# The first token group of a gated-layer and attention kernel, laid out anew: x1 made already turned, half of wo transposed in the second group, loads and moves issued elsewhere

## The chip, the cores and the metric

The kernel runs on 1 core of a Trainium2 chip. The metric is the device time of one execution in microseconds (us). The kernel before was run 3 times: 444.74, 445.50 and 445.85 us, median 445.5. One further execution was profiled.

## The reference

The input x has 64 batches of 64 tokens with 512 features. A first layer picks one 64x64 matrix per batch by an index and mixes the 64 tokens with it. A second layer is causal attention with 16 heads of 32, over the 64 tokens of each batch. Both are residual. Everything is float32.

```python
def _L0_cond_ref(x, conditions, weights):            # conditions = itok_B_1_198
    w = weights[conditions]                          # (64, 64, 64)
    return jnp.einsum('bct,bcd->bdt', x, w)
def _L1_cond_ref(h, precision, Wq, Wk, Wv, Wo):      # 16 heads of 32
    q, k, v = proj(h, Wq), proj(h, Wk), proj(h, Wv)  # einsum('bsd,ed->bse') each
    q = q * jnp.minimum(precision, 4.0)[:, None]
    scores = jnp.einsum('bhqd,bhkd->bhqk', q, k) / np.sqrt(32)
    attn = softmax(where(causal, scores, finfo.min), axis=-1)
    out = jnp.einsum('bhqk,bhkd->bhqd', attn, v)     # heads joined again
    return jnp.einsum('bsd,ed->bse', out, Wo)
x = x + _L0_cond_ref(x, itok_B_1_198, L0_cond_weights)      # x: (64, 64, 512) float32
x = x + _L1_cond_ref(x, cond_1[:, None, :], Wq, Wk, Wv, Wo)
```

## The kernel before

Eight batches (512 tokens) make a group, and there are 8 groups (g = 0 to 7). The sum of the first layer and its residual is called x1. It needs one matmul per batch, since the identity is added to the batch's 64x64 matrix in `w_sb` first (`add_eye`). A group needs:

- x1 (`half_layer`, into the four `score` banks), copied to SBUF (`gens`), and x1 transposed with features on partitions (`x1T`). For groups 1 to 7 the transposing is done by VectorE in 32x32 blocks (`turn_x1`) and 16 DMAs (`move_x1T`). For group 0 TensorE transposes it (`transpose_x1_0`).
- q and k projections, four blocks each (`project_T`), v in four (`project_v`), and the output projection (`project_out`). Each product is made of three fp32r matmuls of high and low parts, so every operand is split: ScalarE copies the high part (`x1T_hi`, `weight_high`, `attn_hi`), VectorE subtracts it to get the low part (`x1T_lo`, `weight_low`, `attn_lo`).
- scores (`scores`), mask, row maximum, shift (GpSimd), exp (ScalarE), row sum, normalise (GpSimd), a 32x32 block transpose of the probabilities (`turn_prob`), DMAs that put them in place (`move_prob`), and the products with v (`attend`), in two halves n = 0, 1 of 8 heads.

The order on each engine is written out by hand; semaphores tie the engines. In group 0 (`first_section`) the weights wq, wk and wo also have to be transposed, on TensorE, block by block between the products (`transpose_weight`). The table `FIRST` names the PSUM bank (0 and 1 in `work`, 2 and 3 in `av`) of each product and each transposed weight block of group 0, in the order in which they are filled. wv is turned by VectorE (`turn_wv`) and 16 DMAs (`move_wv`) instead. `attend(0, 1)`, the second half of group 0's attention, runs inside the section of group 1 (`section` with g = 1), as each group's second half runs in the section after it. The start of the program also holds matmuls whose result nobody uses (`warm_up`).

Queues: SyncE (SP) issues most DMAs in order, also the loads of `w_sb` for groups 1 up; group 0's eight matrices are loaded by SP (2, 4), ScalarE (0, 1, 6) and GpSimd (3, 5, 7). In this profile line 372 is every copy of ScalarE, line 200 every load of one 64x64 matrix, line 811 every full q, k or v product, line 824 the first q product in two halves, line 767 a weight transpose, line 774 `half_layer`, line 894 `scores`, line 911 `attend`, line 852 `project_out`.

## Time and profile before

| | us |
|---|---|
| median of 3 runs | 445.5 |
| the profiled execution | 445.32 |
| its span, from the first to the last instruction | 443.6 |
| TensorE (PE) busy | 435.1 (98%) |
| VectorE (DVE) busy | 282.9 (64%) |
| ScalarE (ACT) busy | 129.5 (29%) |
| GpSimd (POOL) busy | 129.9 (29%) |

The profiled execution's own time stands 1.72 us above its span. The 40 slices of the page show PE at 9 tenths or more in all but the first two and the last. The page's chain of work that ended last gives PE 91% of the span and DVE 3%. Busy times are from one execution. A busy share near one says that PE always had something in its pipeline; the short idle times are found in the timeline, where they stand in brackets with what ended them.

### The profile page before, as it was taken

How to read it: one execution, taken by the hardware profiler on the slowest of the kernel's cores; microseconds unless marked ns; L12 is line 12 of the kernel's file. 1: busy time of each engine (PE TensorE's matmuls, PEld its weight loads, DVE VectorE, ACT ScalarE, POOL GpSimd, SP SyncE). 2: the span in 40 equal slices, each digit the busy share in tenths (PEclk: the TensorE clock that was granted, in tenths of full speed). 3: DMA queues.
4: the chain of work that ended last, by engine and by line, in shares of the span. 5: the costliest groups of instructions: out<-in, count | busy, mean ns of one | idle time of the engine just before them, and what ended most of it. 6: DMA issues, size and time to landing. Idle time of an engine off the chain costs nothing.

```text
span 443.6 us, 13487 instructions
## 1 busy us (share of the span) xinstructions
PE 435.1 (98%) x5876; PEld 349.7 (79%) x5876; DVE 282.9 (64%) x354; ACT 129.5 (29%) x207; POOL 129.9 (29%) x80
## 2 busy tenths in 40 slices
PE   7899999999999999999999999999999999999997
PEld 6787776888878888788887888788887788888876
DVE  2739995588537865378635885468844686457742
ACT  2327353134132331324113340313413232123300
POOL 3103450165003630056200670017500463015600
PEclk9999999999999999999999999999999999999999
DMA  6964422433233332414324241243320313200242
GB/s 188 313 184 104 110 47 52 105 79 93 84 85 67 94 117 72 100 41 105 106 50 103 61 114 72 49 108 88 105 79 20 80 39 98 74 3 1 73 121 95
DMA packets 40059, 39.70 MB, mean 89 GB/s; under 512 B 9042, under 2 KB 25794, under 8 KB 40002
## 3 DMA queue, kind: packets, MB, share of 16 engines
q1 hardware_dynamic: 39106, 37.90, 32.4%
q8 instruction: 46, 0.75, 0.7%
q10 hardware_dynamic: 672, 0.84, 0.7%
q0 software_dynamic: 224, 0.12, 0.1%
q14 instruction: 11, 0.09, 0.1%
HBM read 13.66 MB, written 8.39 MB: 50 GB/s over the span
## 4 chain that ended last, share of the span: by engine, by line
PE 91%; DVE 3%; POOL 1%; ACT 1%; DMA 1%; ACTq 1%; issue 1%; DVEq 0%
PE work L811 54%; PE work L852 19%; PE score L894 5%; PE av L911 5%; PE score L774 3%; PE av L811 2%; DMA w_sb<-in_L_cond_weights_dram 1%; POOL prob L339 1%; PE work L824 1%; ACT x L372 1%; DVE rowmax L584 1%; DVE turned_x L552 1%; DVE prob L577 1%; POOL prob L334 0%; DVE wvT_l L525 0%
## 5 line engine op out<-in xcount | busy, mean ns | idle before, releaser
L334 POOL TENSOR_TENSOR prob<-prob,rowmax 128x1024 f32<-128x1024 f32 x32 | 61.4, 1920 | 249.2 <-DVE rowmax L584 249.2
L339 POOL TENSOR_TENSOR prob<-prob,rowinv 128x1024 f32<-128x1024 f32 x32 | 62.9, 1965 | 28.6 <-DVE rowinv L590 28.5
L588 DVE TENSOR_REDUCE rowsum<-prob 128x16 f32<-128x1024 f32 x32 | 39.0, 1218 | 22.6 <-ACT prob L418 22.6
L811 PE MATMUL work<-wvT_h,x1T_l 128*128 128x512 f32 x124 | 49.3, 398 | 0.2 <-DVE wvT_l L525 0.2
L577 DVE TENSOR_TENSOR prob<-score,mask 128x1024 f32<-128x1024 f32 x32 | 38.6, 1210 | 16.4 <-PE score L894 16.4
L372 ACT ACTIVATE KT<-work 128x512 f32<-128x512 f32 x30 | 17.9, 598 | 104.6 <-PE work L811 104.0
L811 PE MATMUL work<-wvT_h,x1T_h 128*128 128x512 f32 x124 | 48.4, 390 | 0.0
L811 PE MATMUL work<-wvT_l,x1T_h 128*128 128x512 f32 x124 | 48.3, 390 | 0.0
L811 PE MATMUL work<-x1T_h,wqT_l 128*128 128x512 f32 x116 | 47.5, 410 | 0.3 <-DVE x1T_l L557 0.3
L811 PE MATMUL work<-x1T_h,wkT_l 128*128 128x512 f32 x120 | 47.0, 392 | 0.0
L811 PE MATMUL work<-x1T_l,wkT_h 128*128 128x512 f32 x120 | 46.7, 389 | 0.0
L811 PE MATMUL work<-x1T_h,wkT_h 128*128 128x512 f32 x120 | 46.7, 389 | 0.0
L418 ACT ACTIVATE prob<-prob 128x1024 f32<-128x1024 f32 x32 | 33.9, 1059 | 43.8 <-POOL prob L334 43.8
L811 PE MATMUL work<-x1T_h,wqT_h 128*128 128x512 f32 x116 | 45.4, 391 | 0.0
L811 PE MATMUL work<-x1T_l,wqT_h 128*128 128x512 f32 x116 | 45.3, 390 | 0.0
L852 PE MATMUL work<-woT_h,attnT_l 128*128 128x512 f32 x112 | 43.7, 390 | 0.0
L852 PE MATMUL work<-woT_l,attnT_h 128*128 128x512 f32 x112 | 43.6, 389 | 0.0
L852 PE MATMUL work<-woT_h,attnT_h 128*128 128x512 f32 x112 | 43.6, 389 | 0.0
L565 DVE TENSOR_TENSOR QT<-work,beta 128x512 f32<-128x512 f32 x30 | 20.6, 688 | 35.6 <-PE work L811 35.5
L596 DVE STREAM_TRANSPOSE probT<-prob 128x1024 f32<-128x1024 f32 x32 | 39.2, 1227 | 6.2 <-PE av L911 5.3
L584 DVE TENSOR_REDUCE rowmax<-prob 128x16 f32<-128x1024 f32 x32 | 38.9, 1217 | 0.8
L603 DVE TENSOR_TENSOR attnT_l<-av,attnT_h 128x512 fp32r<-128x512 f32 x28 | 17.8, 675 | 31.9 <-ACT attnT_h L372 31.9
(124 smaller groups left out, 679.4 us busy)
## 6 DMA issues: line engine op xcount, KB each, us to landing
probT<-probT SPq DMA_DIRECT2D x64, 128.0 KB, 2.3
out_dram<-x SPq DMA_DIRECT2D x31, 256.0 KB, 2.0
...
```

What stands on the lines that cost most here:

```text
L334: nc.gpsimd.tensor_tensor(prob[:, c], prob[:, c], broadcast(rowmax, c), ALU.subtract).then_inc(shifted, 1)
L339: nc.gpsimd.tensor_tensor(prob[:, c], prob[:, c], broadcast(rowinv, c), ALU.mult).then_inc(normed, 1)
L372: return nc.scalar.activation(o, i, ACT.Copy)
L418: nc.scalar.activation(prob[:, c], prob[:, c], ACT.Exp, scale=INV_SQRT).then_inc(exped, 1)
L577: nc.vector.tensor_tensor(prob[:, c].rearrange("q (r p) k -> q r p k", r=R), score[:, :, n * 256:(n + 1) * 256].rearrange("q r (p k) -> q ...
L584: nc.vector.reduce_max(rowmax[:, c, :], prob[:, c], AX_X).then_inc(maxed, 1)
L588: nc.vector.reduce_sum(rowsum[:, c, :], prob[:, c], AX_X).then_inc(summed, 1)
L596: nc.vector.transpose(probT[:, c % 2, 1:3, :].rearrange("q h (s k) -> q h s k", k=B32), prob[:, c].rearrange("q s (h k) -> q h s k", h=2)) ...
L811: last = nc.tensor.matmul(bank, left[a](c), right[b](c), start=(n == 0), stop=(n == 3 * C - 1))
L852: last = nc.tensor.matmul(bank, a[:, c, p * P:(p + 1) * P], w[:, c, :], start=(c == 0 and a is low), stop=(c == C - 1 and w is wT_h["wo"] ...
L894: last = nc.tensor.matmul(score[b2 * HALF:(b2 + 1) * HALF, r, (c % 2 * PAIRS + p) * S:(c % 2 * PAIRS + p + 1) * S], QT[r * HD:(r + 1) * HD ...
L911: last = nc.tensor.matmul(av[r * HD:(r + 1) * HD, b2, (c % 2 * PAIRS + p) * S:(c % 2 * PAIRS + p + 1) * S], V[b2 * HALF:(b2 + 1) * HALF, p ...
```

## The change

In group 0:

- x1 comes out of the matmul already turned: `turned_layer_0` takes x as the stationary operand (64x128) and `w_sb` as the moving one (64 columns), 16 matmuls for each half of the group, straight into four banks. The 16 transposes of x1 and the waits for its copy are gone. x1 itself is still made by `half_layer`, its first half between the two turned ones and its second after the second half of the first q product. The unused matmuls are 10 and 16 of 32x64 instead of 6 and 8 of 128x128.
- SP waits for the matrix of batch 4 before it issues wq block 1, wk, wv and the rest. All eight matrices of group 1 are loaded by GpSimd (before: four by SP).
- VectorE's copies of the causal mask move from the start to a place ahead of `add_eye(1)`. Its second copy of x1 moves behind `q_scale(0)`.
- The DMAs of `move_prob(0, 0)` are issued by ScalarE, ahead of `v_copy(1)`; on SP the 16 DMAs of `move_x1T(1)` follow each other without it.
- wo's blocks 2 and 3 are transposed in the section of group 1 instead of before `v2` and `v3`: block 2 after `k0`, once `attn_lo(0, 0)` and `attn_lo(0, 1)` are done (their banks are the ones that `attend(0, 0)` filled), block 3 after `q1`. Their high and low parts are made there too. `v3` is copied by ScalarE instead of VectorE, and ScalarE splits x1T of group 1 ahead of `exp(0, 3)` instead of behind it.
- The loops over the groups on ScalarE and VectorE are written out (range instead of Fori).

```diff
@@
 FIRST = {"wq0": 0, "wq1": 1, "q0": 0, "wk0": 3, "q1": 2, "wk1": 1, "k0": 0, "wq2": 3, "k1": 2, "wq3": 1, "q2": 0,
-         "wk2": 3, "q3": 2, "wk3": 1, "k2": 0, "k3": 2, "wo0": 3, "v0": 0, "wo1": 1, "v1": 2, "wo2": 3, "v2": 0,
-         "wo3": 2, "v3": 1}
+         "wk2": 3, "q3": 2, "wk3": 1, "k2": 0, "k3": 2, "wo0": 3, "v0": 0, "wo1": 1, "v1": 2, "v2": 0, "v3": 1,
+         "wo2": 2, "wo3": 3}
 STEADY = {f: n % 2 for n, f in enumerate("q0 k0 q1 k1 q2 k2 q3 k3 v0 v1 v2 v3 o0 o1 o2 o3".split())}
...
 W0_SP, W0_ACT, W0_POOL = (2, 4), (0, 1, 6), (3, 5, 7)
-W1_SP, W1_POOL = (0, 1, 2, 3), (4, 5, 6, 7)
@@
+    def x1T_bank_0(p):
+
+        return (av, score)[p // 2][:, p // 2 * 2 + p % 2, :]
+
@@
     x0_loaded = [sem(f"x0_loaded{a}") for a in range(2)]
-    w1_loaded = {b: sem(f"w1_loaded{b}") for b in W1_POOL}
+    w1_loaded = {b: sem(f"w1_loaded{b}") for b in range(GB)}
     wv_turned = sem("wv_turned")
@@
+    def move_prob_on(engine):
+        for b2 in range(2):
+            q0, q1 = b2 * HALF, b2 * HALF + B32
+            engine.dma_start(probT[q0:q0 + B32, :, 2, :], probT[q1:q1 + B32, :, 1, :]).then_inc(probT_moved, 16)
+            engine.dma_start(probT[q0:q0 + B32, :, 0, :], probT[q0:q0 + B32, :, 1, :]).then_inc(probT_moved, 16)
+
@@
             sp.wait_ge(turned, g * C + 2 * n + 2)
-            for b2 in range(2):
-                q0, q1 = b2 * HALF, b2 * HALF + B32
-                sp.dma_start(probT[q0:q0 + B32, :, 2, :], probT[q1:q1 + B32, :, 1, :]).then_inc(probT_moved, 16)
-                sp.dma_start(probT[q0:q0 + B32, :, 0, :], probT[q0:q0 + B32, :, 1, :]).then_inc(probT_moved, 16)
+            move_prob_on(sp)
@@
+
+        sp.wait_ge(w0_loaded[W0_SP[-1]], 16)
         sp.dma_start(raw["wq"][:, 1], w_chunks["wq"][:, 1]).then_inc(wq_loaded[1], 16)
@@
                 load_x(1)
-                load_w(1, W1_SP, [w_loaded] * GB)
                 sp.dma_start(raw["wo"], w_chunks["wo"]).then_inc(raw_loaded["wo"], 16)
...
                 load_x(2)
-                load_w(2, range(1), [w_loaded] * GB)
-                move_x1T(1, range(R - 1))
-                move_prob(0, 0)
-                move_x1T(1, range(R - 1, R))
-                load_w(2, range(1, GB), [w_loaded] * GB)
+                move_x1T(1)
+                load_w(2, range(GB), [w_loaded] * GB)
                 return
@@
         pool.wait_ge(layer_full, 2)
-        for b in W1_POOL:
+        for b in range(GB):
             load_one_w(pool, 1, b, w1_loaded[b])
@@
         def x1T_high_0(p):
-            act.wait_ge(x1_0_full, p + 1)
-            copy(x1T_h[:, :, p * P:(p + 1) * P], av[:, p % 2, :].rearrange("q (c t) -> q c t", c=C)
+            act.wait_ge(x1_0_full, p // 2 + 1)
+            copy(x1T_h[:, :, p * P:(p + 1) * P], x1T_bank_0(p).rearrange("q (c t) -> q c t", c=C)
                  ).then_inc(x1T_high, 1)
@@
-        def x1T_hi(g, c, after=None):
+        def x1T_hi(g, c):
             if c == 0:
-                if after is not None:
-
-                    act.wait_ge(full[after.bank("v3")], after.filled("v3"))
                 act.wait_ge(x1T_moved, g * (16 * R * R))
@@
             weight_high(sec, "wk", 0)
+            x1_copy(0, 0, 2)
             weight_high(sec, "wk", 1)
@@
             weight_high(sec, "wo", 1)
+            act.wait_ge(probT_zero, 1)
+            act.wait_ge(turned, 2)
+            move_prob_on(act)
             v_copy(sec, 1)
-            weight_high(sec, "wo", 2)
             exp(0, 2)
             v_copy(sec, 2)
-            weight_high(sec, "wo", 3)
+            v_copy(sec, 3)
+            for c in range(C):
+                x1T_hi(1, c)
             exp(0, 3)
-            for c in range(C):
-                x1T_hi(1, c, section_first)
...
             k_copy(sec, 0)
+            if g == 1:
+                weight_high(section_first, "wo", 2)
+                weight_high(section_first, "wo", 3)
             k_copy(sec, 1)
@@
         weight_high(section_first, "wq", 0)
-        x1_copy(0, 0, 0)
         x1T_high_0(0)
         x1T_high_0(1)
-        x1_copy(0, 0, 2)
+        x1_copy(0, 0, 0)
         x1T_high_0(2)
...
         first_section(section_first)
-        with act.Fori(1, G - GENS, GENS) as g:
-            for i in range(GENS):
-                section(steady(g + i), (1 + i) % GENS)
+        for g in range(1, G - 1):
+            section(steady(g), g % GENS)
         section(section_last, (G - 1) % GENS)
@@
             nc.vector.tensor_tensor(x1T_l[:, :, p * P:(p + 1) * P],
-                                    av[:, p % 2, :].rearrange("q (c t) -> q c t", c=C),
+                                    x1T_bank_0(p).rearrange("q (c t) -> q c t", c=C),
                                     x1T_h[:, :, p * P:(p + 1) * P].bitcast(F32), ALU.subtract
@@
             if isinstance(g, int) and g == 1:
-                for b in W1_POOL:
+                for b in range(GB):
                     dve.wait_ge(w1_loaded[b], 16)
-            dve.wait_ge(w_loaded, g * (16 * GB) - 16 * len(W1_POOL))
+            else:
+                dve.wait_ge(w_loaded, (g - 1) * (16 * GB))
             nc.vector.tensor_tensor(w_sb[:].rearrange("q a m d -> q (a m) d"),
@@
-        def last_v(sec):
-            dve.wait_ge(full[sec.bank("v3")], sec.filled("v3"))
-            nc.vector.tensor_copy(V[:, 3, :], bank_of(sec, "v3")).then_inc(emptied[sec.bank("v3")], 1)
-
@@
             q_scale(sec, 0)
+            x1_copy_0(3)
             turn_wv(0)
@@
             weight_low(sec, "wq", 3)
+            dve.wait_ge(tri_ready, 1)
+            nc.vector.tensor_copy(mask[0:HALF, :], tri[0:HALF, 0:HALF]).then_inc(mask_ready, 1)
+            nc.vector.tensor_copy(mask[HALF:P, :], tri[HALF:P, HALF:P]).then_inc(mask_ready, 1)
             add_eye(1)
             q_scale(sec, 2)
+            dve.wait_ge(mask_ready, 2)
             mask_scores(0, 0)
@@
             max_rows(0, 3)
-            weight_low(sec, "wo", 2)
             sum_rows(0, 2)
-            weight_low(sec, "wo", 3)
-            last_v(sec)
             for c in range(C):
@@
             attn_lo(g - 1, 1)
-            if not sec.last:
+            if g == 1:
+                weight_low(section_first, "wo", 2)
+            elif not sec.last:
                 add_eye(g + 1)
             q_scale(sec, 1)
+            if g == 1:
+                weight_low(section_first, "wo", 3)
+                add_eye(2)
             attn_lo(g - 1, 2)
@@
         nc.vector.tensor_copy(eye[HALF:P, :], ident[HALF:P, HALF:P]).then_inc(eye_ready, 1)
-        dve.wait_ge(tri_ready, 1)
-        nc.vector.tensor_copy(mask[0:HALF, :], tri[0:HALF, 0:HALF]).then_inc(mask_ready, 1)
-        nc.vector.tensor_copy(mask[HALF:P, :], tri[HALF:P, HALF:P]).then_inc(mask_ready, 1)
         dve.wait_ge(eye_ready, 2)
...
         add_eye_0(1)
+        for p in range(PAIRS):
+            x1T_low_0(p)
         x1_copy_0(1)
-        x1T_low_0(0)
-        x1T_low_0(1)
-        x1_copy_0(3)
-        x1T_low_0(2)
-        x1T_low_0(3)
         weight_low(section_first, "wq", 1)
...
         nc.vector.tensor_scalar(beta[:, :], beta[:, :], BETA_MAX, None, ALU.min).then_inc(beta_ready, 1)
-        dve.wait_ge(mask_ready, 2)
         dve.wait_ge(beta_ready, 1)
         first_section(section_first)
-        with dve.Fori(1, G - GENS, GENS) as g:
-            for i in range(GENS):
-                section(steady(g + i), (1 + i) % GENS)
+        for g in range(1, G - 1):
+            section(steady(g), g % GENS)
         section(section_last, (G - 1) % GENS)
@@
-        def first_layer_0(a):
+        def turned_layer_0(a):
+
...
             pe.wait_ge(x0_loaded[a], 32)
-            half_layer(a)
+            for m in range(2):
+                for c in range(C):
+                    for h in range(2):
+                        last = nc.tensor.matmul(x1T_bank_0(2 * a + h)[:, c * P + m * HALF:c * P + (m + 1) * HALF],
+                                                x_sb[h * HALF:(h + 1) * HALF, a, m, c * P:(c + 1) * P],
+                                                w_sb[h * HALF:(h + 1) * HALF, a, m, :], start=True, stop=True)
+            last.then_inc(x1_0_full, 1)
@@
-
-        def transpose_x1_0(p):
-
-            pe.wait_ge(x1_0_copied if p % 2 else x1_copied, p // 2 + 1)
-            if p >= 2:
-                pe.wait_ge(x1T_low, p - 1)
-            for c in range(C):
-                last = nc.tensor.transpose(av[:, p % 2, c * P:(c + 1) * P], gens[0][:, p, c * P:(c + 1) * P],
-                                           ident[:, :])
-            last.then_inc(x1_0_full, 1)
@@
             transpose_weight(sec, "wq", 1)
+            transpose_weight(sec, "wk", 0)
             first_q(sec, 1)
-            transpose_weight(sec, "wk", 0)
+
+            half_layer(1)
             project_T(sec, "q", 1)
@@
             project_v(sec, 1)
-            transpose_weight(sec, "wo", 2)
             project_v(sec, 2)
-            transpose_weight(sec, "wo", 3)
             project_v(sec, 3)
-            for f in ("wo2", "wo3"):
+            for f in ("wo0", "v1"):
                 pe.wait_ge(emptied[sec.bank(f)], sec.filled(f))
@@
             project_T(sec, "k", 0)
+            if g == 1:
+
+                pe.wait_ge(attn_done, 2)
+                transpose_weight(section_first, "wo", 2)
             project_T(sec, "q", 1)
+            if g == 1:
+                transpose_weight(section_first, "wo", 3)
             project_T(sec, "k", 1)
+            if g == 1:
+                for f in ("wo2", "wo3"):
+                    pe.wait_ge(emptied[section_first.bank(f)], section_first.filled(f))
             attend(g - 1, 1)
@@
             for _ in range(n):
-                nc.tensor.matmul(av[:, 0, 0:P], ident[:, :], ident[:, :], start=True, stop=True)
+                nc.tensor.matmul(av[0:B32, 0, 0:HALF], ident[:, 0:B32], ident[:, 0:HALF], start=True, stop=True)
         pe.wait_ge(ident_ready, 1)
-        warm_up(6)
+        warm_up(10)
         transpose_weight(section_first, "wq", 0)
-        warm_up(8)
-        first_layer_0(0)
-        transpose_x1_0(0)
-        transpose_x1_0(1)
-        first_layer_0(1)
-        transpose_x1_0(2)
-        transpose_x1_0(3)
+        warm_up(16)
+        turned_layer_0(0)
+        half_layer(0)
+        turned_layer_0(1)
         first_section(section_first)
```

TensorE, start of the program, before (`av<-ident 128x128` are the unused matmuls, `av<-ident,x1_0` the transposes of x1):

```order
L996 MATMUL av<-ident 128x128 x5
L767 MATMUL work<-ident,prob 128x128 [waits wq0_loaded]
L767 MATMUL work<-ident,prob 128x128 x3
L996 MATMUL av<-ident 128x128 x8
L774 MATMUL score<-x_sb,w_sb 64x512 [waits x0_loaded0,w_0_ready]
L774 MATMUL score<-x_sb,w_sb 64x512 x3
L800 MATMUL av<-ident,x1_0 128x128 [waits x1_copied]
L800 MATMUL av<-ident,x1_0 128x128 x3
L800 MATMUL av<-ident,x1_0 128x128 [waits x1_0_copied]
L800 MATMUL av<-ident,x1_0 128x128 x3
L774 MATMUL score<-x_sb,w_sb 64x512 [waits x0_loaded1,w_0_ready]
```

and now (`128x64` are the turned matmuls):

```order
L1003 MATMUL av<-ident 32x64 x9
L768 MATMUL work<-ident,prob 128x128 [waits wq0_loaded]
L768 MATMUL work<-ident,prob 128x128 x3
L1003 MATMUL av<-ident 32x64 x16
L787 MATMUL av<-w_sb,x_sb 128x64 [waits x0_loaded0,w_0_ready]
L787 MATMUL av<-w_sb,x_sb 128x64 x15
L775 MATMUL score<-x_sb,w_sb 64x512 x4
L787 MATMUL score<-w_sb,x_sb 128x64 [waits x0_loaded1,w_0_ready]
L787 MATMUL score<-w_sb,x_sb 128x64 x15
L822 MATMUL work<-x1T_h,wqT_l 128x256 [waits x1T_low,emptied0]
```

The eight waits on copied x1 ahead of transposes are gone; what remains are two waits on loads and one on x1T's low part.

TensorE, section of group 1, now: the last matmuls of `k0`, the transposes of wo's block 2, and the first of `q1` (before, the first of `q1` followed the last of `k0` directly):

```order
L809 MATMUL work<-x1T_h,wkT_l 128x512
L809 MATMUL work<-x1T_l,wkT_h 128x512
L809 MATMUL work<-x1T_h,wkT_h 128x512
L768 MATMUL av<-ident,x1_2 128x128 [waits emptied2,attn_done]
L768 MATMUL av<-ident,x1_2 128x128 x3
L809 MATMUL work<-x1T_h,wqT_l 128x512 [waits emptied0]
```

A wait on `attn_done`, which VectorE's `attn_lo` raises, now stands between two products.

VectorE around the boundary of groups 0 and 1, before (`x1T_l` is `x1T_lo(1, c)`, `rowsum` here `sum_rows(0, 2)` and `sum_rows(0, 3)`):

```order
L588 TENSOR_REDUCE rowsum<-prob 128x16 [waits exped]
L590 RECIPROCAL rowinv<-rowsum 128x16 [waits summed]
L501 TENSOR_TENSOR woT_l<-av,woT_h 128x4x128 [waits high_done]
L572 COPY V<-work 128x512 [waits full1]
L557 TENSOR_TENSOR x1T_l<-x1T,x1T_h 128x4x4x32 [waits x1T_high] x4
L588 TENSOR_REDUCE rowsum<-prob 128x16 [waits exped]
```

and now, through `attn_lo(0, 0)` and `attn_lo(0, 1)` (`attnT_l`):

```order
L590 TENSOR_REDUCE rowsum<-prob 128x16 [waits exped]
L592 RECIPROCAL rowinv<-rowsum 128x16 [waits summed]
L563 TENSOR_TENSOR x1T_l<-x1T,x1T_h 128x4x4x32 [waits x1T_high] x4
L590 TENSOR_REDUCE rowsum<-prob 128x16 [waits exped]
L592 RECIPROCAL rowinv<-rowsum 128x16 [waits summed]
L598 STREAM_TRANSPOSE probT<-prob 128x1024 [waits av_full,normed]
L571 TENSOR_TENSOR QT<-work,beta 128x512 [waits full0]
L598 STREAM_TRANSPOSE probT<-prob 128x1024 [waits av_full,normed]
L605 TENSOR_TENSOR attnT_l<-av,attnT_h 128x2x4x64 [waits attn_high] x2
L506 TENSOR_TENSOR woT_l<-av,woT_h 128x4x128 [waits high_done]
```

The low part of a wo block and the copy of v3 have left the row ahead of `x1T_lo`; from `x1T_lo` to `attn_lo(0, 1)` the row is what it was.

## Rows read from the trace of the kernel before

**Rows 1.** Busy us (x instructions) by stage and engine, granted clock, DMA share, GB/s
```profile
0.00:14.07 14.07, 9.67 (x56) 7.31 (x56) 5.02 (x11) 4.47 (x7) 3.82 (x12) 1.00 0.77 230
...
75.00:429.00 354.00, 353.85 (x4972) 284.09 (x4966) 228.95 (x275) 99.54 (x157) 108.31 (x56) 1.00 0.30 77
```

**Rows 2.** Chain that ended last, in order of time: start us, us, what
```profile
12.34 1.06 PE score L774 x8
...
15.17 1.43 PE work L824 x12
16.60 0.44 PE work L767 x4
...
18.90 2.77 PE av L811 x12
```

**Rows 3.** The same chain, 60 to 73 us
```profile
60.52 0.93 DVE x1T_l L557
...
61.58 11.13 PE work L811 x48
```

**Rows 4.** PE timeline: start us, us, engine line op, tile, count
```profile
31.19 1.83 PE L894 MATMUL score<-KT,QT 32*64 32x64 f32 x128
...
50.06 0.47 PE L811 MATMUL av<-wvT_h,x1T_l 128*128 128x512 f32 x1
```

**Rows 5.** The same chain, scores and x1 of later groups
```profile
82.92 1.62 PE score L894 x92
...
127.70 1.88 PE score L774 x16
```

**Rows 6.** Load of w_sb issued by ScalarE at 4.46 us
```profile
DMA to landing us min/median/max: 2.6/2.6/2.6
```

**Rows 7.** Timeline, 7 to 8.7 us, GpSimd and VectorE
```profile
7.08 0.94 POOL L327 MEMSET probT<- 128x1024 f32 x1
7.16 0.91 DVE L724 COPY mask<-tri 64x64 f32<-64x64 f32 x1 [5.12 <-POOL tri L324]
...
8.32 0.29 DVE L535 TENSOR_TENSOR w_sb<-w_sb,eye 128x128 f32<-128x128 f32 x1
```

**Rows 8.** PE timeline, the unused matmuls
```profile
1.66 2.93 PE L996 MATMUL av<-ident 128*128 128x128 f32 x12 [1.66 <-POOL ident L316]
...
5.23 2.67 PE L996 MATMUL av<-ident 128*128 128x128 f32 x16
```

**Rows 9.** The same chain, at 6.33 us
```profile
6.33 4.21 DMA w_sb<-in_L_cond_weights_dram
```

**Rows 10.** VectorE timeline, three of the four turns of wv
```profile
20.41 1.88 DVE L520 STREAM_TRANSPOSE V<-x 128x512 f32<-128x512 f32 x3
```

**Rows 11.** ScalarE timeline, 35 to 40 us
```profile
35.23 2.19 ACT L372 ACTIVATE wvT_h<-attnT_h 128x512 fp32r<-128x512 f32 x4 [0.99 <-DMA attnT_h<-V]
37.46 2.07 ACT L372 ACTIVATE x<-score 128x512 f32<-128x512 f32 x4
```

**Rows 12.** GpSimd's first and last load for group 1, issue
```profile
14.59 0.54 POOL L200 DMA_DIRECT2D w_sb<-in_L_cond_weights_dram  x1 [6.57 <-issue]
...
17.99 0.52 POOL L200 DMA_DIRECT2D w_sb<-in_L_cond_weights_dram  x1 [0.62 <-issue]
```

**Rows 13.** GpSimd timeline
```profile
58.98 1.91 POOL L339 TENSOR_TENSOR prob<-prob,rowinv 128x1024 f32<-128x1024 f32 x1
```

**Rows 14.** VectorE timeline: sum_rows(0, 3), and attn_lo(0, 0) and (0, 1)
```profile
63.17 1.21 DVE L588 TENSOR_REDUCE rowsum<-prob 128x16 f32<-128x1024 f32 x1
...
67.85 1.25 DVE L603 TENSOR_TENSOR attnT_l<-av,attnT_h 128x512 fp32r<-128x512 f32 x2
```

**Rows 15.** Unused matmuls early and late: ns min/median/max, first and last start us
```profile
L996 PE MATMUL av<-ident x5: 421/421/421, 2.5 to 3.3; 128*128 128x128 f32 x5
...
L996 PE MATMUL av<-ident x5: 275/275/275, 7.2 to 7.6; 128*128 128x128 f32 x5
```

**Rows 16.** GpSimd's third load for group 1, issued at 16.85 us
```profile
DMA to landing us min/median/max: 7.0/7.0/7.0
```

## Prediction

> **What bounds the kernel now.** I read the busy times by stage first. From 75 to 429 us PE is busy 353.85 of 354.00 us, while DVE and POOL are not; in the first 14.07 us it is busy only 9.67 us [rows 1]. So time can be won or lost in three ways: PE work added or removed, PE waiting at the start, and PE waiting where the groups 0 and 1 meet. The chain in order of time shows the start as a relay: x1's first layer, copies, transposes, and only at 15.17 us the first q product [rows 2]. It reaches the product q1 at 18.90 us; that is my mark for the start. Between 60 and 62 us it leaves PE for DVE: x1T_lo(1, 0) takes 0.93 us, and PE starts q0 of group 1 behind it at 61.58 [rows 3]. From there to the end PE runs practically without a gap. What is late at 61.58, or stops PE behind it, goes into the result in full.
>
> **The start.** PE's new row is two turned layers of length t, a half layer, q0's first half, two weight transposes, q0's second half, a half layer. With the old rows' durations (half layer 1.06, q0 half 1.43, transposes 0.44 each [rows 2]) that is 2t + 2 x 1.06 + 2 x 1.43 + 2 x 0.44 = 2t + 5.86 us. The waits on x1's copy are gone. What comes in their place, the splits of x1T, is hidden: after a turned layer ACT and DVE need some 2 us for two banks, and PE has a half layer and a turned layer, or 2.3 us of q0 and transposes, to do meanwhile.
>
> The turned layer is in no row. It is 16 fp32 matmuls of 64 rows, 128 stationary and 64 moving columns, over two row halves. A matmul of fp32 shows as two records (64 matmuls, x128 [rows 4]), so 16 records to a row half. x1's layer over four array tiles took 1.06 us with 2 records to a tile [rows 2] and 1.88 with 4 [rows 5]: 0.41 us for each and 0.24 once. 64 moving columns instead of 512 make 0.051 of the 0.41. If the stationary loads hide behind other matmuls, t = 16 x 0.051 + 0.24 = 1.06 us. The scores, on eight tiles with 64 moving and 64 stationary columns, took 1.62 us [rows 5], so (1.62 - 0.24) / 16 = 0.086 a record, 0.035 more than the moving; twice the stationary columns would make that 0.070, and t = 2.2. Neither row is nearer, so I take the middle, 1.6, and keep both ends. (The Trainium skill, TensorE: Matmul & The Clock Gate, section LDWEIGHTS, gives a load as columns / 1.2 in ns, whatever the rows: 107 ns for 128 columns. As an estimate by that page, unhidden, a record costs 0.158 and t = 2.8, and the forecast would be 2.4 us higher. The scores' 0.035 for 64 columns is under its 53 ns, so the trace bears it out only in part.)
>
> When can it begin? Batches 0 to 3 must be loaded. The one issued at 4.46 us landed 2.6 us later, at 7.06 [rows 6]. Before, DVE's mask copy came first: it stood from 7.16 to 8.07 while GpSimd cleared probT from 7.08 to 8.02, where its twin fitted in between 8.07 and 8.32, the start of add_eye_0(0) [rows 7]. The mask copies are moved away, but add_eye_0(0) now becomes ready about 7.25, inside the same GpSimd operation. I take it that it waits likewise: 8.02 + 0.06 + 0.29, PE at 8.37, where it was 8.67. (SBUF — State Buffer, section SBUF: two separate sides, in the Trainium skill, says otherwise: a DVE operation with two SBUF inputs is locked out only by a GpSimd operation that reads SBUF, and clearing reads nothing. By that add_eye_0(0) runs at 7.25 and PE could begin near 7.6. That goes into the second rival.) PE's unused matmuls could end later than that: 28 records in two batches before [rows 8], now 52 with half the moving columns. At half the old spacing they end near 7.6, with the scores' extra 0.035 on each near 9.0.
>
> So q1 begins at 8.37 + 3.2 + 5.86 = 17.43 us, 1.47 earlier. Holding back the large loads lets the batches of the second half land sooner than the 4.21 us of one issued at 6.33 [rows 9]. That is worth nothing here, since PE comes to the second turned layer only at 8.37 + 1.6 + 1.06 = 11.0, after 10.54 plus the 0.29 of adding the identity. Nor does it cost: the loads start some 0.7 us later and are needed more than that after they landed.
>
> **On the way through group 0.** Not all of 1.47 arrives. DVE now copies x1's last part after q_scale(0), directly ahead of turn_wv. It is at that copy at 17.43 + 0.06, and 0.6 for it and 3.1 for the four turns and a weight_low (1.88 for three turns, so 0.63 each) make 21.2, against 20.41 + 1.88 = 22.29 before [rows 10]: 1.1 earlier. wv's 16 moves follow, then ACT's four splits of wv, which ended at 37.42, 0.04 before ACT copied the new x1 at 37.46 [rows 11]. That path gains 1.1, so the start is worth about 1.17 us (0.30 lost) when DVE goes on.
>
> Three edits I cost at nothing. ACT's four prob moves hold v_copy(1) back by at most their issue, 4 x 0.54 us by GpSimd's rate [rows 12]; v1 ends near 52.8 [rows 4], and its bank is needed only at attend(0, 0), some 6 us later. x1T's moves in one piece land 2.6 us earlier, but the split waits for v3, not for them. The written-out loops change nothing where PE is never idle.
>
> **Where the groups meet.** PE saves the two wo transposes, 0.88 us, ahead of attend(0, 0), and reaches v3's end at 50.06 + 3 x 2.76 = 58.34 [rows 4] in old times. (Old times: those of the trace, before the start's gain is taken off.) v3 is copied by 59.1, x1T_hi(1, 0) done at 59.7. But GpSimd normalises from 58.98 to 60.89 [rows 13], and x1T_lo, whose two inputs are in SBUF, took 0.93 us at 60.52 [rows 3], where the other three took (63.17 - 61.45) / 3 = 0.57 each [rows 14]: it stood until GpSimd was done. It will again, so it ends at 61.45 as before, and q0 starts at 61.58. The 0.88 us saved turn into PE waiting.
>
> Then the new wait. q0 and k0 take 11.13 / 2 = 5.56 us [rows 3], so PE stands before wo's block 2 at 67.14. attn_lo(0, 1) ended at 67.85 + 1.25 = 69.10 [rows 14]. Between x1T_lo and it DVE's row is unchanged; exp(0, 3), now behind the four splits of x1T, ends near 59.1 + 2.2 + 1.1 = 62.4 (four splits of wv took 2.19 [rows 11]), still before the row sum that needs it at 63.17 [rows 14]. So PE waits 69.10 - 67.14 = 1.96 us where it waited for nothing. Behind it in PE's row are block 2's transposes (0.44), q1, block 3's (0.44), k1 and attend(0, 1). The latter's prob moves are in place by then, and the high and low parts of both blocks are ready within the 2.8 us of a product. q1 to the end of the program is late by 1.96 + 0.88 = 2.84 us in old times.
>
> **The sum.** 445.32 (the profiled execution) - 1.17 + 1.96 + 0.88 = 446.99, say 447.0 us. The profiled execution stands 0.18 below the median of the runs, 445.5.
>
> **Rivals.**
> 1. *The start gains more and pays for the wait.* With t = 1.06 and PE beginning at 7.6 us, q1 comes at 7.6 + 2.12 + 5.86 = 15.6, 3.3 earlier, 3.0 after wv's path: 445.32 - 3.0 + 2.84 = 445.2. With only one of the two, 446.0 to 446.2. For it: the loads of stationary columns hid entirely in x1's layer. Against: the mask copy's 0.91 us, and the scores' extra 0.035.
> 2. *Faster: no lock.* x1T_lo(1, 0) runs at 59.7, before GpSimd takes its input, or in a gap of it. Then q0 starts at 60.5, 1.0 us earlier, all of DVE's row behind it too. With rival 1's start this makes 444.1 or less, with mine 446.0. It decides only if the start is worth 3 us. Against it is the 0.93 us of [rows 3].
> 3. *PE stays at the lower rate longer.* The same unused matmul took 421 ns early and 275 ns later [rows 15], although the granted clock reads 1.00 throughout [rows 1]; the step came between 3.3 and 7.2 us, after PE had been busy since 1.66 [rows 8], and looks like one from the lower to the upper of the clock's two levels, 1.2 and 2.4 GHz. The new unused matmuls fill a quarter of the array's columns. If the step comes only after the first turned layer, that layer takes 1.4 us more and the rest of the unused matmuls, at twice 0.06 for about 15 records, 0.9: about 449.
> 4. *Group 1's matrices land late.* GpSimd now issues eight, each 1.13 us after the other (14.59 to 17.99 for four [rows 12]), and begins after the second half layer, at 17.43: the last goes out at 17.43 + 1.2 + 7 x 1.13 = 26.5. The latest of the old four took 7.0 us to land [rows 16]. At 2.6 us it is there at 29.1, in time; at 7.0 at 33.5, while the mask, queued behind add_eye(1), has its scores at 31.9. That delays x1 of group 1 and all of DVE by up to 2.7 us: 449.5. The old four were under way while wq, wk, wv and wo were loading; at 26 us little else is, so the short landing is the likelier.
>
> **How the numbers follow.** My forecast, 446.4 to 447.9, has 0.44; rival 1 has 0.28, rival 2 0.08, rival 3 0.10, rival 4 0.10. A measurement of this kernel can tell 0.3% (1.34 us) from no change: below 444.16 is faster, above 446.84 slower. Of my own case 0.31 lie above 446.84 and 0.13 below; of rival 1 0.05 are faster, the rest the same; of rival 2 0.06 faster. That makes 0.11 faster, 0.38 the same, 0.51 slower. For the range: at the low end rival 1's 445.2 less a little, 444.9; at the high end t = 2.2 with a start at 9.0 gives 9.0 + 4.4 + 5.86 = 19.3, no gain, and 448.2, and part of rivals 3 and 4, 448.9.
>
> **What would show it.** In the new trace: q1's first matmul of group 0 near 17.4 us, each turned layer 1.6 us; add_eye_0(0) standing beside GpSimd's clearing; x1T_lo(1, 0) ending when GpSimd's normalising ends, with PE idle about 1.2 us before q0; and above all PE idle about 2 us before the transposes of wo's block 2, released by attn_lo. If that last wait is under 1 us, the forecast is wrong in its main term; if q1 of group 0 comes before 16 us, in its second.

## The result and the profile after: 448.2 us against 445.1 us

The changed kernel took 448.17 us (median of 5 runs, 446.97 to 450.59), the kernel before in the same comparison 445.13 us (5 runs, 444.74 to 445.85). The ratio is 1.0073, 95% interval 1.005 to 1.0095, so it is slower by 0.7%. The forecast was 447.0 us in a range of 444.9 to 448.9. The profiled execution took 446.97 us with a span of 445.2, 1.65 us more than the profiled execution before. The five runs of the changed kernel fall into three at a mean granted clock of 1.00 (446.97, 447.61, 448.17) and two below it (449.23 at 0.996, 450.59 at 0.992).

| profiled execution, us | before | after |
|---|---|---|
| time / span | 445.32 / 443.6 | 446.97 / 445.2 |
| PE busy | 435.1 | 435.2 |
| q1 of group 0 | 18.90 | 18.03 |
| first v0 matmul | 44.97 | 46.01 |
| q0 of group 1 | 61.58 | 62.67 |
| attend(0, 1) | 72.72 | 76.67 |
| q2 of group 1 | 77.22 | 79.96 |
| last attend | 427.77 | 429.92 |

The lower rows of the table are starts on TensorE, in us from the start of each span. The busy times of the changed kernel by stage, in the columns of [rows 1]:

```profile
0.00:14.07 14.07, 11.42 (x137) 9.74 (x138) 3.20 (x8) 4.70 (x8) 3.82 (x12) 1.00 0.76 218
14.07:75.00 60.93, 56.15 (x643) 43.95 (x643) 45.22 (x63) 22.98 (x40) 19.76 (x16) 1.00 0.52 131
75.00:429.00 354.00, 354.00 (x4981) 284.33 (x4980) 228.83 (x276) 100.51 (x159) 108.37 (x56) 1.00 0.30 76
```

Behind 75 us TensorE is busy throughout, as before. The loss is in the middle row: 60.93 - 56.15 = 4.78 us of idle TensorE. Four waits hold 4.61 of it. Three of them in the timeline of the changed kernel (start, duration, and in brackets the idle time before and what ended it):

```profile
36.39 1.95 PE L775 MATMUL score<-x_sb,w_sb 64*64 64x512 f32 x16 [0.86 <-DVE prob L579]
...
62.45 0.30 PE L909 MATMUL av<-probT,V 64*32 64x64 f32 x2 [1.44 <-issue]
...
70.04 0.65 PE L768 MATMUL av<-ident,x 128*128 128x128 f32 x4 [1.59 <-DVE attnT_l L605]
```

The fourth is 0.72 us ahead of v0 (before: 0.21). The last row is the wait that the forecast put at 1.96 us. The 1.44 us stand ahead of the last two records of attend(0, 0), and the profile names no releaser for them. They end 0.12 us behind x1T_lo(1, 0), which is done at 62.33 and for which q0 of group 1 waits right behind. That the one caused the other is not shown: in c_lock and c_comb below, the same kind of idle time outlasts x1T_lo(1, 0) by 0.6 us and more.

The start of the changed kernel, in TensorE's timeline:

```profile
7.50 2.00 PE L787 MATMUL av<-w_sb,x_sb 64*128 64x64 f32 x32 [0.48 <-DVE w_sb L540]
9.44 1.09 PE L775 MATMUL score<-x_sb,w_sb 64*64 64x512 f32 x8
11.04 2.00 PE L787 MATMUL score<-w_sb,x_sb 64*128 64x64 f32 x32 [0.51 <-DVE w_sb L540]
```

A turned layer takes 2.00 us, and the second one waits for its matrices. GpSimd's clearing and VectorE's addition beside it, for [rows 7]:

```profile
7.09 0.94 POOL L331 MEMSET probT<- 128x1024 f32 x1
7.16 0.29 DVE L540 TENSOR_TENSOR w_sb<-w_sb,eye 128x128 f32<-128x128 f32 x1 [5.11 <-DMA w_sb<-in_L_cond_weights_dram]
```

Adding the identity, with two inputs in SBUF, ran inside the clearing and took its usual 0.29 us. GpSimd, ScalarE and VectorE where the groups meet, against [rows 3, 13, 14]:

```profile
59.88 1.90 POOL L343 TENSOR_TENSOR prob<-prob,rowinv 128x1024 f32<-128x1024 f32 x1
60.06 2.18 ACT L376 ACTIVATE x1T_h<-x1T 128x512 fp32r<-128x512 f32 x4
60.72 3.42 DVE L563 TENSOR_TENSOR x1T_l<-x1T,x1T_h 128x512 fp32r<-128x512 f32 x4 [1.14 <-ACT x1T_h L376]
```

The four subtracts began at 60.72, inside GpSimd's normalise (59.88 to 61.78). The first took 1.61 us, the others 0.68. Before, the normalise had begun 0.90 us earlier [rows 13] and the first took 0.93 [rows 3].

Two more places of the chain of work that ended last, for the stretch behind 75 us. In the kernel before (start, duration, what):

```profile
74.13 1.86 PE score L774 x11
75.99 0.15 issue
76.14 1.08 PE score L774 x5
...
429.18 0.64 issue
```

and first_layer(2) in the changed kernel:

```profile
78.09 1.88 PE score L775 x16
```

The same layer took 3.09 us before (74.13 to 77.22) and 1.88 now.

### The profile page after: what moved, and what is told of

It reads as the page before. It is cut to its first block, busy times and chain, and to the rows that moved or that the text cites. A ratio compares the mean times of both kernels' runs of the same rounds, so it can differ in the third digit from the quotient of the medians.

```text
span 445.2 us, 13420 instructions
## 1 busy us (share of the span) xinstructions
PE 435.2 (98%) x5948; PEld 349.4 (78%) x5948; DVE 282.2 (63%) x353; ACT 129.3 (29%) x208; POOL 131.9 (30%) x84
## 4 chain that ended last, share of the span: by engine, by line
PE 85%; DVE 4%; SPq 2%; POOL 2%; DMA 2%; issue 1%; ACT 1%; ACTq 1%; DVEq 0%; POOLq 0%
PE work L809 52%; PE work L850 19%; PE score L892 5%; PE av L909 5%; PE score L775 3%; SPq L236 2%; POOL prob L343 2%; DMA w_sb<-in_L_cond_weights_dram 1%; DMA attnT_h<-V 1%; PE work L822 1%; DVE probT L598 1%; DVE rowmax L586 1%; DVE V L525 1%; DVE turned_x L558 1%; DVE prob L579 1%
```

## The experiments

All were timed in three sets, each beside the kernel before and on the same chip as it. Before measured 445.29, 445.45 and 445.38 us in them. The changed kernel was not timed again, so a difference from it goes by the two ratios to before. The question in all of them is which part of the change loses the 3 us: the wait on attn_lo, the later loads, the unused matmuls, or the lock on x1T_lo.

### What undoes one part

**wo's blocks 2 and 3 back in group 0** (u_wo):

```diff
-                transpose_weight(section_first, "wo", 2)      # section of group 1
-                transpose_weight(section_first, "wo", 3)
+                transpose_weight(sec, "wo", 2)                # behind project_v(sec, 1)
+                transpose_weight(sec, "wo", 3)                # behind project_v(sec, 2)
```

> The changed kernel with one part undone: wo's blocks 2 and 3 are transposed and split in group 0 again, before v2 and v3. Theory (the new wait costs): PE starts q0 of group 1 at about 62.7 us as in the changed kernel, because x1T_lo sets it, and then runs q0 to k1 without a wait, so that attend(0, 1) starts near 73.8 us instead of 76.7; the execution is 2 to 2.8 us shorter than the changed kernel, about 445 us, equal to the kernel before. Rival (what was lost was lost before 62 us, in the first group): attend(0, 1) comes at about the same time, and the time stays at 447 to 448 us.

Measured: 445.24 us, ratio 1.0007 [0.9984, 1.003]. Undoing this one part gives back 2.9 us, all of the loss; the intervals of the two ratios do not meet. In its profile q0 of group 1 starts at 62.10 and nothing waits behind it until attend(0, 1). What remains is no faster than before, although q1 of group 0 comes earlier: with the loads as the change has them, the new start brings nothing that lasts.

**The same part alone on the kernel before** (s_wo): the same edit the other way, and the loops written out.

> The kernel before, with one part of the change alone: wo's blocks 2 and 3 transposed in the section of group 1 (and, for that, their splits there and the group loops written out); the start, the loads and the probability moves stay as before. Theory A (the wait on attn_lo is the whole loss): q0 of group 1 stays near 61.6 us, TensorE stands idle 1.9 us ahead of wo's block 2, released by attnT_l, attend(0, 1) comes near 75.5 instead of 72.72; the kernel before lost 1.2 and 0.64 us in two stalls with no releaser behind that point, and they go, so the profiled execution ends 1.0 to 1.9 us later, 446.3 to 447.2 us, and the median may be higher where executions read a mean granted clock under 1. Theory B (the loss of the changed kernel needs the later loads and wv moves too): below 445.9.

Measured: 449.43 us, ratio 1.0084 [1.006, 1.0108], so 4.0 us over before; its profiled execution, at a granted clock of 1.00 throughout, 447.96. Its two waits on TensorE, in its timeline:

```profile
62.04 0.47 PE L813 MATMUL work<-x1T_h,wqT_l 128*128 128x512 f32 x1 [1.71 <-DVE x1T_l L557]
...
69.61 0.66 PE L769 MATMUL av<-ident,x 128*128 128x128 f32 x4 [1.86 <-DVE attnT_l L603]
```

The second is the new wait by itself, 1.86 us where 1.96 were forecast. The first is the forecast's other term, saved transposes that turn into waiting for x1T_lo (0.30 us of idle before, now 1.71), but not by the lock that the forecast named: here the first subtract began at 61.20, as GpSimd's normalise ended (59.37 to 61.27), and took 0.69 us. It waited for ScalarE's split, which began at 60.54 behind exp(0, 3). A part of this kernel's loss is also older than its edit. SP's queue at the start is that of the kernel before, and yet the 16 moves of wv took longer in this execution:

```profile
22.41 12.10 SPq L227 DMA_DIRECT2D attnT_h<-V  x16
```

Before it was 22.31 and 10.64 us. v0 began at 45.50, behind 0.73 us of idle, 0.53 us later than before. The profiled execution lost 2.64 us, near the 2.84 of the forecast for this part, but with that 0.53 in it and with most of the first stall of the kernel before gone (first_layer(2) took 2.03 us in place of 3.09). Of the six runs the two at a mean granted clock of 1.00 took 447.15 and 447.96 us, the four at 0.996 or 0.992 took 448.88 to 450.55. The profiled execution was expected at 446.3 to 447.2. The expected end of the second stall was wrong too: this kernel still has it, 1.03 us ahead of 432.39.

**The old unused matmuls** (u_warm):

```diff
-    nc.tensor.matmul(av[0:B32, 0, 0:HALF], ident[:, 0:B32], ident[:, 0:HALF], ...)   # 10 and 16
+    nc.tensor.matmul(av[:, 0, 0:P], ident[:, :], ident[:, :], ...)                  # 6 and 8
```

> The changed kernel with the unused matmuls of before (6 and 8 of 128x128 instead of 10 and 16 of 32x64). Two of the five executions of the changed kernel had a mean TensorE clock of 0.996 and 0.992 and were 1.9 and 3.3 us longer than the others. Theory (the small unused matmuls sometimes do not raise the clock in time): all executions here have a mean clock of 1.000 and lie within 1 us, median 447.0 to 447.6. Rival (the clock's dips are chance and come in any kernel): dips here too. In the profile the turned layer should begin within 0.3 us of 7.5 us either way.

Measured: 448.70 us, ratio 1.0074 [1.0049, 1.01]: as slow as the changed kernel, so the small unused matmuls are not what makes it slow, and a lowered clock comes without them too: five of these six runs had a mean of 0.992 to 0.996. This profiled execution (450.75 us) shows one close up. TensorE at first_layer(1):

```profile
38.55 3.09 PE L775 MATMUL score<-x_sb,w_sb 64*64 64x512 f32 x16 [3.01 <-DVE prob L579]
```

and by stretch: us, PE busy (x), granted clock, DMA share, GB/s:

```profile
36.00:40.00 4.00, 1.46 (x12) 0.90 0.02 4
40.00:44.00 4.00, 4.00 (x19) 0.67 0.17 51
44.00:72.00 28.00, 25.10 (x355) 1.00 0.40 94
72.00:76.00 4.00, 3.70 (x13) 0.67 0.58 131
76.00:80.00 4.00, 4.00 (x19) 0.90 0.00 0
```

Two stretches at a lower clock, each behind a wait: 3.01 us of idle before 38.55, and 1.88 us ahead of wo's block 2 at 72.30. first_layer(1) took 3.09 us in place of 1.95. In slices of 1 us the clock reads 0.50 at its lowest, the lower of the two levels (1.2 against 2.4 GHz).

### What follows from the later loads

**GpSimd loads the first four matrices of group 1 as soon as the first half layer frees their place** (u_w1):

```diff
-            pool.wait_ge(layer_full, 2)
             for b in range(GB):
+                pool.wait_ge(layer_full, b // 4 + 1)
                 load_one_w(pool, 1, b, w1_loaded[b])
```

> The changed kernel, but GpSimd loads the first four matrices of group 1 as soon as the first half layer has read its half (at 10.5 us), and only the other four after the second half layer (18 us). Theory 1 (the wv moves are the bound after 30 us): PE no longer idles 0.86 us before first_layer(1), but ScalarE copies x1 at 38.5 us as before, since its splits of wv end then; the time changes by less than 0.4 us. Theory 2 (the late matrices are the bound): everything from 36 us on comes 0.9 us earlier, and the time falls by 0.9 us to about 446.2.

Measured: 447.56 us, ratio 1.0051 [1.0027, 1.0075]. The point estimate is 0.6 us under the changed kernel, and the intervals overlap. The trace is clearer. VectorE's add_eye(1) in the changed kernel:

```profile
32.95 0.42 DVE L549 TENSOR_TENSOR w_sb<-w_sb,eye 128x256 f32<-128x256 f32 x1 [3.44 <-DMA w_sb<-in_L_cond_weights_dram]
```

The same row with the early loads:

```profile
29.77 0.43 DVE L549 TENSOR_TENSOR w_sb<-w_sb,eye 128x256 f32<-128x256 f32 x1 [0.22 <-DMA w_sb<-in_L_cond_weights_dram]
```

The 0.86 us ahead of first_layer(1) is gone, and q0 of group 1 begins at 61.87 instead of 62.67. v0 gains only 0.61 us of it (45.40), as TensorE then waits 0.49 and 0.70 us for what stands behind wv's moves, which took 12.58 us. So rival 4 of the prediction was real at about a third of the size it gave (up to 2.7 us).

**The load of wo behind the moves of wv** (u_woload in the changed kernel, s_woload in the kernel before):

```diff
-                    sp.dma_start(raw["wo"], w_chunks["wo"]).then_inc(raw_loaded["wo"], 16)
                     move_wv()
+                    sp.dma_start(raw["wo"], w_chunks["wo"]).then_inc(raw_loaded["wo"], 16)
```

> The changed kernel, but SyncE issues the load of wo after the 16 wv moves instead of ahead of them. Theory (the wo load of 1 MB and the x load hold up the wv moves, whose issue took 13.24 us instead of 10.64): issue of the 16 moves takes 10.6 to 11.5 us from 21.1 us, the splits of wv start at 34.5 us instead of 36.44, and the time falls by 0.2 us at least, up to 1.0 us if the late matrices of group 1 do not hold. Rival (the eight loads by GpSimd, not wo, slow the moves): the moves take 13 us again and the time stays.

Measured: 446.74 us, ratio 1.0023 [1.0004, 1.0042]. In its profile (mean clock 0.996, late by some 2.5 us from the start on) the 16 moves took 11.20 us.

> The kernel before with the load of wo issued behind the 16 moves of wv instead of ahead of them, nothing else. Theory A (SP's issue of the moves is what sets wv's splits and v0): the moves' issues begin 1 us earlier, wvT_h starts at 34 to 34.6 instead of 35.23, and the 0.21 us of idle at v0 goes, little else: median 444.9 to 445.5, no difference. Theory B (the gain of the combined version comes from here and not from the start): median 444.6 or less.

Measured: 445.16 us, ratio 0.9981 [0.9955, 1.0007], no difference that can be measured. In the kernel before the 16 moves took 10.44 us instead of 10.64 and wvT_h came at 35.03 instead of 35.23; the 0.21 us of idle at v0 stayed, against the expectation. In the changed kernel it helps (446.74 against 448.17, and the intervals do not meet). There the moves' issue took:

```profile
21.77 13.24 SPq L236 DMA_DIRECT2D attnT_h<-V  x16
```

Why it took 13.24 us and not 10.64 is not shown. The load of wo and GpSimd's eight loads were under way at the same time, but the same 16 moves also took 12.10 us in s_wo, with the queue of the kernel before, and 12.20 in c_best below, with the load of wo behind them: single executions differ by as much as the edit is worth.

**The new start alone** (s_start): the kernel before with the turned layers, the small unused matmuls and the later copies. ScalarE also copies v3 and splits x1T earlier, as in the changed kernel, and the loops are written out.

```diff
 W0_SP, W0_ACT, W0_POOL = (2, 4), (0, 1, 6), (3, 5, 7)
+W1_SP, W1_POOL = (0, 1, 2, 3), (4, 5, 6, 7)
...
-            sp.wait_ge(w0_loaded[W0_SP[-1]], 16)
...
                 load_x(1)
+                load_w(1, W1_SP, [w_loaded] * GB)
```

> The kernel before with the new start alone: the turned layers, the small unused matmuls, the later mask copies and x1 copies. The wo blocks, the loads of group 1, the queue of SP at the start and the probability moves are those of the kernel before; ScalarE still copies v3 and splits x1T ahead of exp(0, 3). Theory A (the start is worth 0.87 us at q1 and keeps less on the way): first_layer(1) has no idle time ahead of it, as group 1's matrices land as before; v0 near 44.3 to 44.6, q0 of group 1 at 60.9 to 61.3; median 444.3 to 445.0. Rival (the start is eaten by the moves of wv, which set v0, and by GpSimd's normalise, which sets q0): q0 of group 1 at 61.5 or later, median 445.1 to 445.6.

Measured: 449.77 us, ratio 1.0088 [1.0054, 1.0122]: neither the theory nor the rival. The largest wait on another engine in all these traces stands in its timeline, on SP's queue and TensorE:

```profile
20.29 2.60 SPq L225 DMA_DIRECT2D x_sb<-in_x_dram  x4
...
23.65 4.27 SPq L204 DMA_DIRECT2D w_sb<-in_L_cond_weights_dram  x4
...
27.97 1.48 SPq L279 DMA_DIRECT2D x<-in_L_cond_Wo_dram  x1
29.49 11.31 SPq L237 DMA_DIRECT2D attnT_h<-V  x16
...
47.61 0.60 PE L805 MATMUL av<-x1T_h,wkT_l 128*128 128x512 f32 x1 [4.74 <-DVE wkT_l L506]
```

SP's row for group 1 begins when both half layers are done. In the kernel before the second one ended at 12.34 + 1.06 = 13.40 us [rows 2]; the new order puts it behind q0, and it ends at 18.0 us in the changed kernel and at 20.2 here (where the granted clock was also at 0.50 from 14 to 17 us). With four matrices still in SP's row, wv's moves are issued at 29.49 instead of 22.31, ScalarE stands before wvT_h until 42.22 with the split of wk's block 3 behind it, and TensorE is idle for 4.74 us. So giving all eight loads to GpSimd is not an extra of the change: with the old loads, and without the hold-back, the new start is 4.4 us slower than the kernel before.

**No hold-back** (c_nohold): the combined version c_best below, without SP's wait on the matrix of batch 4.

```diff
-            sp.wait_ge(w0_loaded[W0_SP[-1]], 16)
```

> The combined version (wo blocks in group 0, early loads of group 1, load of wo behind the moves) without SP's wait on the matrix of batch 4, so that the large loads are issued at once. Theory A (holding back buys nothing): the second turned layer starts within 0.4 us of the 11.12 of the combined version, median 444.0 to 444.6. Rival (the large loads delay the matrices of batches 4 to 7): turned layer 1 begins at 12 us or later, idle time over 1 us ahead of it, median 445.0 or more, and more executions with a mean granted clock under 1.

Measured: 444.76 us, ratio 0.9992 [0.9961, 1.0023]. The second turned layer of this kernel:

```profile
12.13 2.00 PE L782 MATMUL score<-w_sb,x_sb 64*128 64x64 f32 x32 [0.94 <-DVE w_sb L538]
```

and of c_best, with the hold-back:

```profile
11.12 2.00 PE L783 MATMUL score<-w_sb,x_sb 64*128 64x64 f32 x32 [0.36 <-DVE w_sb L539]
```

It begins 1.0 us later without the wait (0.4 of it stood already at the first one, 8.17 against 7.74), and the granted clock reads 0.82 at 12 to 16 us and 0.76 at 16 to 20. Four of its 12 runs had a mean clock under 1.00, one of 12 with the hold-back, though in another set, in which before had fewer too. The medians differ by 0.5 us, which the intervals do not tell apart. What the hold-back is worth stays open. Of the nine traces with it, the second turned layer begins between 10.87 and 11.12 in six, but at 12.08, 12.41 and 12.44 in u_woload, c_late and c_lock; without it, at 12.13 here and at 11.68 in s_start. So two executions that differ by 1.0 us do not show that the edit makes the difference.

### What repairs the meeting of the groups

**Block 2 behind q1** (c_late):

```diff
                 project_T(sec, "k", 0)
-                if g == 1:
-                    pe.wait_ge(attn_done, 2)
-                    transpose_weight(section_first, "wo", 2)
                 project_T(sec, "q", 1)
                 if g == 1:
+                    pe.wait_ge(attn_done, 2)
+                    transpose_weight(section_first, "wo", 2)
                     transpose_weight(section_first, "wo", 3)
```

> The changed kernel with wo's block 2 transposed after q1 instead of ahead of it, beside block 3, so that TensorE does q1 while VectorE is at attn_lo. Theory A (the loss is the wait): no idle time of TensorE ahead of block 2; q0, k0 and q1 end 8.4 us after q0 begins, near 71.1, behind attn_lo(0, 1) at 70.0; attend(0, 1) comes 1.6 us earlier than in the changed kernel, near 75.1, and all behind it, so the profiled execution reads 445.4; and with the stall gone fewer executions show a lowered clock, so the median is below 446.2. Rival (k1 or attend(0, 1) then waits for the splits of both blocks, made one after the other behind attn_lo): TensorE idles 0.6 us or more ahead of attend(0, 1), and less than 1 us is won: 446.0 or more.

Measured: 445.37 us, ratio 1.0002 [0.9989, 1.0016]. Moving four transposes behind one product gives back 2.8 us, as much as taking both blocks out of the section. TensorE goes through them without a wait:

```profile
74.87 1.03 PE L768 MATMUL av<-ident,x 128*128 128x128 f32 x8
```

(This profiled execution was late from the start on, by 1.87 us of idle ahead of its second turned layer and a granted clock of 0.50 from 13 to 19 us, so its times are read as differences only.) The rival, a wait for the splits ahead of attend(0, 1), did not come.

**GpSimd's normalise behind x1T_lo** (c_lock), on top of that:

```diff
+                    if isinstance(g, int) and g == 0 and c == 2:
+                        pool.wait_ge(x1T_low, 2 * C)
                     normalise(g, c)
```

> The kernel of the run before in this set (block 2 after q1), and GpSimd's normalise of part 2 of group 0 waits until x1T_lo(1, 3) is done. Theory A (x1T_lo(1, 0) stood in the way of GpSimd's two-input pass over SBUF): its first subtract takes 0.68 us instead of 1.61, and q0 of group 1 begins 0.9 us earlier than in the changed kernel, near 61.7. GpSimd's normalise then begins near 63.4 instead of 59.9, its result is there at 65.3 and turn_prob(0, 2) 0.1 us later or not at all; attn_lo(0, 1) ends at 70.0 to 70.8, and TensorE reaches block 2 at 70.1: 0.2 to 0.9 us of idle there, so 0 to 0.7 us net. Rival (the 1.61 us are no lock, the instruction waited for something else): the first subtract stays above 1.3 us.

Measured: 445.33 us, ratio 1.0001 [0.9976, 1.0026]. VectorE's four subtracts in c_late:

```profile
64.88 3.40 DVE L563 TENSOR_TENSOR x1T_l<-x1T,x1T_h 128x512 fp32r<-128x512 f32 x4 [1.16 <-ACT x1T_h L376]
```

and in c_lock:

```profile
67.14 2.50 DVE L565 TENSOR_TENSOR x1T_l<-x1T,x1T_h 128x512 fp32r<-128x512 f32 x4 [1.31 <-ACT x1T_h L378]
```

0.90 us less with no GpSimd pass beside them. The first of the four took 1.60 us in c_late and 0.68 in c_lock: the lock is shown. c_comb below, with the same edit and a granted clock of 1.00 throughout, agrees:

```profile
59.55 2.49 DVE L565 TENSOR_TENSOR x1T_l<-x1T,x1T_h 128x512 fp32r<-128x512 f32 x4 [1.05 <-ACT x1T_h L378]
```

But q0 of group 1 hardly gains by it, where 0.9 us were expected. From the first matmul of attend(0, 0) to that of q0 it is 3.21 us in the changed kernel, 3.00 in c_late, 2.80 in c_lock and 2.90 in c_comb. In c_lock x1T_lo(1, 0) is done at 67.82, and TensorE stays idle until 68.46 all the same, for 1.11 us with no releaser named, and begins q0 at 68.69. So the lock was worth 0.1 to 0.4 us of TensorE's time here, and what makes the rest of that idle time stays open. In time the two versions do not differ (445.33 and 445.37); their intervals would still allow a gain of 1 us.

**Two combined versions.** c_best is the changed kernel with the wo blocks in group 0, the early loads and the load of wo behind the moves. c_comb keeps the wo blocks in the section of group 1, with block 2 behind q1, the normalise behind x1T_lo, and the same two edits of the loads.

> The changed kernel with wo's blocks 2 and 3 back in group 0, the first four matrices of group 1 loaded as soon as the first half layer has freed their place, and the load of wo issued behind the 16 moves of wv. Theory: no idle time of TensorE ahead of first_layer(1) (0.9 us in the run with the wo blocks back) and wv's copies end earlier, so v0 comes 0.6 to 1.2 us earlier than its 45.48 us there; median 443.6 to 444.6 us, 0.2 to 0.4% under the kernel before. Rival (the gain ends in GpSimd's pass at x1T_lo(1, 0), which sets q0 of group 1): q0 stays near 61.6 and the time at 445.

> The changed kernel with four repairs: wo's block 2 behind q1, GpSimd's normalise(0, 2) behind x1T_lo(1, 3), the first four matrices of group 1 loaded early, the load of wo behind the moves of wv. It keeps the wo blocks in the section of group 1, so it has 0.88 us less of TensorE work ahead of q0 of group 1, and the same work in all. Theory (the loads gave the combined version with wo in group 0 about 1 us): the same 1 us comes on top of the 445.3 of the version with q1 ahead of block 2: median 444.0 to 444.6, as good as the other, not better, as VectorE's row sets attn_lo and so attend(0, 1). If it is 443.5 or less, moving the wo blocks is itself worth something once nothing waits for them.

Measured: c_best 444.28 us, ratio 0.9972 [0.9954, 0.999]; c_comb 443.55 us, ratio 0.9953 [0.9932, 0.9973], all 12 runs at 1.00 or 0.999. Both beat both kernels. c_comb had been expected at 444.0 to 444.6. In c_comb the chain of waits reads, from 59.8 us on (start, us, what):

```profile
59.80 1.16 issue
60.96 0.30 PE av L911 x2
61.26 8.39 PE work L811 x36
69.65 0.87 PE av L770 x8
70.53 2.73 PE work L811 x12
73.26 1.42 PE av L911 x91
74.68 1.88 PE score L777 x16
76.55 3.64 PE work L811 x15
```

No wait is left behind q0 (the 1.16 us ahead of it are those without a releaser), and the 0.87 us of transposes stand where VectorE has caught up; q2 comes at 76.55, 0.67 us before the kernel before. At v0 the kernel is at 44.94, level with 44.97 before: even here the earlier start is gone by then. Whether moving the wo blocks is itself worth the 0.7 us between the two versions stays open: the intervals overlap, and c_comb has the later normalise as well. c_best's trace also has a wait of its own, 0.66 us ahead of the transposes at 56.91, released by ScalarE's copy of v1, which stands behind the four prob moves in its row.

## Why the prediction came out as it did

The direction was right and the main term was there, at 1.59 us in place of 1.96. The total was 1.2 us under the median and 0.02 above the profiled execution; that closeness is luck, since several steps missed in opposite directions.

- *The new wait.* Forecast 1.96 us; measured 1.59 in the changed kernel, 1.86 with the part alone. The mechanism is the one named: attn_lo(0, 1) releases it, and all behind it in TensorE's row is late. Removing the wait alone gives 2.8 us back (c_late).
- *The 0.88 us that turn into waiting.* They did: q0 began at 62.67, although the transposes were gone. x1T_lo(1, 0) ended at 62.33 instead of 61.45, since GpSimd's normalise came 0.90 us later, behind a row of VectorE that was late by then, and c_lock shows the lock itself. The forecast had the lock as the one thing that holds q0. There it was wrong: with the lock removed TensorE still stood idle for 1.11 and 1.16 us (c_lock, c_comb), and in s_wo the same 0.88 us were lost to ScalarE's split, without a lock.
- *The start.* The forecast had q1 at 17.43, 1.47 us earlier; it came at 18.03, 0.87 earlier. The mis-sized term is t: 2.00 us, not the middle value of 1.6 (twice 0.4). The terms hold to 0.1 us: 7.50 + 2 x 2.00 + 5.86 = 17.36, and 0.51 us of idle ahead of the second layer and 0.16 of changeovers make up the rest. The other failed step is that add_eye_0(0) would wait for GpSimd's clearing: TensorE began at 7.50 instead of 8.37. (The Trainium skill, SBUF — State Buffer, section SBUF: two separate sides, has a VectorE operation with two SBUF inputs locked out only by a GpSimd operation that reads SBUF; the trace agrees, 0.29 us inside a clearing of 0.94. The prediction put this start of 7.6 into its first rival, not, as it says, the second. The estimate from the Trainium skill, TensorE: Matmul & The Clock Gate, section LDWEIGHTS, was 2.8 us for the layer; 2.00 was measured, between it and the middle.)
- *Holding back the loads costs and gains nothing.* The reason given for this missed: TensorE was at the second layer by 10.5 us and not 11.0, so it waited 0.51 us for the matrices, and their landing does count. Whether the hold-back changes that landing is open (c_nohold).
- *The start arrives at q0 of group 1 less 0.30 us.* This is the step that failed worst: nothing arrives. By v0 the changed kernel was 1.04 us behind the kernel before, 1.91 us lost from 18 to 46 us. The 0.86 us before first_layer(1) come from matrices of group 1 that landed late (u_w1 takes them away). Idle times of 0.17 us at 41.83 and 0.72 instead of 0.21 at v0 stand behind wv's moves, which took 13.24 us of issue. How much of that the change makes is not shown, since s_wo has the same 0.73 us at v0 with the old start and the old queue. The remaining 0.37 no row names. The forecast had the moves starting 1.1 us earlier and counted their length as unchanged; they began 0.54 us earlier and took 2.6 longer. Rival 4, at 0.10, was nearly half of this. (Its 2.7 us have no working: its own landing at 33.5 against scores at 31.9 makes 1.6. The 0.30 that the path was to lose has none either; the path's own figures, 1.1 of 1.47, make it 0.4.)
- *Behind 75 us.* TensorE ran without a gap, as forecast. The kernel before had two stalls with no releaser there ([rows 5] begin behind the first), 1.2 us in first_layer(2) and 0.64 at 429.18, which the changed kernel has not. That took 1.8 us off the loss, and the forecast had counted neither; this is the luck in its total. The loss in the profiled execution is -0.87 + 1.91 + 0.05 + 2.86 up to attend(0, 1), which makes 3.95, less 1.21 and 0.64 for the stalls, less 0.59 that goes little by little from 80 to 428 us, and so 1.5 of the 1.6 us by which the span grew.
- *The median.* It is 3.0 us above before, not 1.65. The profiled execution was the shortest of the five. The others carry a lowered clock or lie up to 1.2 us above it without one. The forecast had taken the clock as a matter of the first microseconds (rival 3). The traces show it behind waits of TensorE as late as 72 us, in some executions and not in others. So a wait can cost more than its length: s_wo lost 1.7 and 2.5 us in its two runs at a clock of 1.00 and 3.4 to 5.1 in the other four.
